# A new slot plan for the bare first batch of a fused attention and mixture-of-experts kernel

## What was changed

Slots before FIRST become 121 (from 149), and BARE is written out by hand. Maxima, joins and the turned rows go by four units (half of the queries, four heads) and not by two; scores of a unit begin 24 slots after the maxima began (39 before) and 8 after its join. In the bare batch the first 24 maxima use two pairs of banks, the others the two banks of one pair singly, with one reduction for each bank; scores alternate between two pairs; probabilities have three buffers for two; the value projections and the last q unit stand in halves beside the first maxima. Four tail tiles (heads to gate input) stand in the slots of the last scores, four after them. 28 weight splits stand before FIRST and 20 behind it (31 and 17 before). Clearing `kz` and the high half of `wqkv` move from VectorE and ScalarE to GpSimd. Queries and keys are laid out so that one transfer places two of three row groups (4 transfers for a unit of half a projection; 12 for a pair of them before), and the first maxima wait for one half of q and k alone. BESIDE follows the same units: its scores begin at slot 62 (78 before), its sums at 177 (180).

```diff
-FIRST = 149
+FIRST = 121
+QK_ORDER = ((0, 0), (0, 1), (1, 1), (1, 0))
+UNITS = 4
+WIDE = 24
-BARE = plan(front=range(8), lags=(2, 2, 3, 4), qk={8: 0, 9: 1, 12: 2, 13: 3},
-            v={15: (0, 1), 17: (2, 3), 19: (4, 5), 21: (6, 7)}, maxima=16, join=(48, 80), scores=55,
-            heads=(91, 97, 103, 109, 122, 124, 126, 128), hlags=(1, 3, 5, 7),
-            hidden=(120, 122, 124, 126, 131, 133, 135, 137), glags=(1, 3, 5), sums=143, onward=148)
+def bare_plan():
+    half = NPROD // 2
+    v, v_evac = {11: ((0, 0, NPROD),)}, {12: (0,)}
+    qk = {7: ((0, 0, NPROD),), 8: ((1, 0, NPROD),), 11: ((2, 0, NPROD),)}
+    qk_evac = {8: 0, 9: 1, 12: 2}
+    for n, u in enumerate((1, 2, 3, None, 4, 5, 6, 7)):
+        k = 13 + 3 * n
+        if u is None:
+            qk[k], qk[k + 1], qk_evac[k + 2] = ((3, 0, half),), ((3, half, NPROD),), 3
+        else:
+            v[k], v[k + 1], v_evac[k + 2] = ((u, 0, half),), ((u, half, NPROD),), (u,)
+    first, last = 37, range(105, 109)
...
+        maxima={13 + i: i for i in range(MAXIMA)}, join=table(29 + 16 * u for u in range(UNITS)),
+        scores={first + i: i for i in range(PAIRS)}, values={first + 2 * i + 3: i for i in range(STEPS)},
+        copy={first + 16 * u + 17: u for u in range(UNITS)},
+        heads=table((78, 81, 84, 90, *last)), project=table((79, 82, 85, 91, *moved(last, 1))),
...
+        x1=table((83, 86, 89, 95, *moved(last, 3))), hnorm=table((85, 88, 91, 97, *moved(last, 4))),
+        hturn=table((87, 92, 94, 103, *moved(last, 4))), hsplit=table((88, 93, 95, 104, *moved(last, 5))),
+        gate=table((106, 107, 108, 109, *moved(last, 6))), sums=115, onward=119)
...
-              v={16: (0, 1), 17: (2, 3), 33: (4, 5), 34: (6, 7)}, maxima=38, join=(70, 102), scores=78,
-              heads=(114, 121, 128, 135, 150, 154, 158, 162), hlags=(2, 3, 5, 6),
-              hidden=(146, 150, 154, 158, 162, 166, 170, 174), glags=(2, 3, 5), sums=180, onward=185)
+                     v={16: (0, 1), 17: (2, 3), 33: (4, 5), 34: (6, 7)}, maxima=38, scores=62,
+                     heads=(103, 110, 117, 124, 147, 151, 155, 159), hlags=(2, 3, 5, 6),
+                     hidden=(143, 147, 151, 155, 159, 163, 167, 171), glags=(2, 3, 5), sums=177, onward=182)
-SPLIT_SLOT = {(9 + 17 * n // 5 if n < 24 else 91 + 7 * (n - 24) if n < 31 else FIRST + 2 + 11 * (n - 31) // 5): n
-              for n in range(NSPLIT)}
+SPLIT_SLOT = {(9, 10, 12)[n] if n < 3 else 13 + 16 * (n - 3) // 5 if n < 25 else 112 + 2 * (n - 25) if n < 28
+              else FIRST + 1 + 2 * (n - 28): n for n in range(NSPLIT)}
...
     def max_bank(b, i):
-        return PAIR[0] if b or i % 2 else EXPERT[0]
+        return PAIR[0] if b else (0, 2)[i % 2] if i < WIDE else EXPERT[0]
     def score_bank(b, i):
-        return EXPERT[0] if b == 0 and i >= PAIRS // 2 and i % 2 else S_BANK
+        return PAIR[1] if b or i % 2 == 0 else PAIR[0]
+    def probs_at(b, i):
+        return p32[:, i % 2] if b else p32_0[:, i % 3]
...
         def maxima(b, i):
             if i == 0:
                 pe.wait_ge(front_lo, (b + 1) * TT)
+                pe.wait_ge(qk32_ready, b * 4 + 2)
+                pe.wait_ge(qk_placed[0], (b + 1) * 64)
+                pe.wait_ge(qk_placed[1], (b + 1) * 64)
+            if i == 8:
+                pe.wait_ge(qk_placed[2], (b + 1) * 64)
+            if i == 32:
+                pe.wait_ge(qk_placed[3], (b + 1) * 64)
...
         def scores(b, i):
+            if i % 16 == 0:
+                pe.wait_ge(m_placed[u], (b + 1) * 32)
+            if b and i:
+                pe.wait_ge(exp_done, b * PAIRS + i)
+            elif b == 0 and i >= 2:
                 pe.wait_ge(exp_done, i - 1)
```

More of the change, by code:

```diff
@@ L57 @@
     qk_evac: dict
[L58 removed]
     v: dict
+    v_evac: dict
     maxima: dict
@@ L75 @@
     onward: int
[L78 to L88, removed]
-    return Plan(
[L90 to L96, removed]
@@ new lines, in moved @@
+def moved(slots, by):
+    return table(k + by for k in slots)
+def bare_plan():
[10 more added lines that the diff above has]
+    first, last = 37, range(105, 109)
+    return Plan(
+        stats=table(range(8)), norm=table(range(1, 9)), turn=table((2, 3, 4, 5, 6, 8, 9, 10)),
+        high=table((3, 4, 5, 6, 7, 9, 10, 11)), low=table(range(4, 12)), qk=qk, qk_evac=qk_evac, v=v, v_evac=v_evac,
+        maxima={13 + i: i for i in range(MAXIMA)}, join=table(29 + 16 * u for u in range(UNITS)),
+        scores={first + i: i for i in range(PAIRS)}, values={first + 2 * i + 3: i for i in range(STEPS)},
+        copy={first + 16 * u + 17: u for u in range(UNITS)},
+        heads=table((78, 81, 84, 90, *last)), project=table((79, 82, 85, 91, *moved(last, 1))),
+        y_evac=table((79, 82, 85, 91, *moved(last, 1))), y_norm=table((81, 84, 87, 93, *moved(last, 2))),
+        x1=table((83, 86, 89, 95, *moved(last, 3))), hnorm=table((85, 88, 91, 97, *moved(last, 4))),
+        hturn=table((87, 92, 94, 103, *moved(last, 4))), hsplit=table((88, 93, 95, 104, *moved(last, 5))),
+        gate=table((106, 107, 108, 109, *moved(last, 6))), sums=115, onward=119)
@@ new lines, in beside_plan @@
+def beside_plan(front, lags, qk, v, maxima, scores, heads, hlags, hidden, glags, sums, onward):
+    return Plan(
+        stats=table(front), norm=moved(front, lags[0]), turn=moved(front, lags[1]), high=moved(front, lags[2]),
+        low=moved(front, lags[3]), qk={k: ((n, 0, NPROD),) for n, k in enumerate(qk)}, qk_evac=moved(qk, 1),
+        v={k: tuple((u, 0, NPROD) for u in us) for k, us in v.items()}, v_evac=v,
+        maxima={maxima + i: i for i in range(MAXIMA)}, join=table(maxima + 16 * u + 16 for u in range(UNITS)),
+        scores={scores + i: i for i in range(PAIRS)}, values={scores + 2 * i + 2: i for i in range(STEPS)},
+        copy={scores + 16 * u + 16: u for u in range(UNITS)}, heads=table(heads), project=moved(heads, hlags[0]),
+        y_evac=moved(heads, hlags[1]), y_norm=moved(heads, hlags[2]), x1=moved(heads, hlags[3]), hnorm=table(hidden),
+        hturn=moved(hidden, glags[0]), hsplit=moved(hidden, glags[1]), gate=moved(hidden, glags[2]), sums=sums,
+        onward=onward)
@@ L194, in program @@
     ot = [small(f"ot{i}", [P, 2, P], F16) for i in range(2)]
-    ms = [small(f"ms{i}", [P, 2, P], F16) for i in range(2)]
+    ms = small("ms", [P, 2, 2, P], F16)
     KINDS = ("x", "y", "x1", "o")
@@ L250, in program @@
     qk_split = sem("qk_split")
-    qk_stored = [sem(f"qk_stored{i}") for i in range(2)]
-    qk_placed = [sem(f"qk_placed{i}") for i in range(2)]
+    qk_stored = [sem(f"qk_stored{i}") for i in range(4)]
+    qk_placed = [sem(f"qk_placed{i}") for i in range(4)]
     v_mm = sem("v_mm")
@@ L260, in program @@
     mlo_done = sem("mlo_done")
-    m_stored = [sem(f"m_stored{i}") for i in range(2)]
-    m_placed = [sem(f"m_placed{i}") for i in range(2)]
+    m_stored = [sem(f"m_stored{u}") for u in range(UNITS)]
+    m_placed = [sem(f"m_placed{u}") for u in range(UNITS)]
     st_ready = sem("st_ready")
@@ L337, in evacuated, with y_bank, oo_bank, y_buf @@
             eng.wait_ge(evac_done, job * HALF_JOB + n + 1)
[L339 to L343, removed]
+    def y_bank(b, t):
+        if b:
+            return PAIR[0]
+        return EXPERT[0] if t < 4 else PAIR[t % 2]
+    def oo_bank(b, t):
+        return O_BANK if b and t >= 4 else y_bank(b, t)
+    def y_buf(b, t):
+        if b:
+            return y_a if t < 4 or t % 2 == 0 else y_b
+        return y_b if t % 2 else y_a
+    def qk_bank(b, n):
+        return QKV[n % 2] if b else (0, 1, 7, 7)[n]
+    def v_bank(b, u):
+        return QKV[u % 2 if b else 0]
     def max_bank(b, i):
-        return PAIR[0] if b or i % 2 else EXPERT[0]
+        return PAIR[0] if b else (0, 2)[i % 2] if i < WIDE else EXPERT[0]
     def score_bank(b, i):
-        return EXPERT[0] if b == 0 and i >= PAIRS // 2 and i % 2 else S_BANK
+        return PAIR[1] if b or i % 2 == 0 else PAIR[0]
     def turn_bank(b, t):
-        return EXPERT[0] if b == 0 and t % 2 else TAIL_TP
+        return PAIR[1] if b else EXPERT[0]
+    def probs_at(b, i):
+        return p32[:, i % 2] if b else p32_0[:, i % 3]
     def x_tile(b, t):
@@ L388, in load_wqkv, with store_qk @@
             sp.dma_start(wqkv[:].rearrange("p a c n -> p (a c n)"), scr["wqkv"]).then_inc(wqkv_in, 16)
-        def store_qk(b, half):
-            sp.wait_ge(qk_split, b * 4 + 2 * half + 2)
+        def store_qk(b, n):
+            half, m = QK_ORDER[n]
+            sp.wait_ge(qk_split, b * 4 + n + 1)
             if b:
[L393 to L397, removed]
@@ L399, in place_qk @@
-        def place_qk(b, half):
-            sp.wait_ge(qk_stored[half], (b + 1) * 64)
+                sp.wait_ge(qk_placed[n], b * 64)
+            for i in range(2):
+                sp.dma_start(scr["qk"][m, :, i, :, half * BANK:(half + 1) * BANK], qks[:, 2 * m + i, :]
+                             ).then_inc(qk_stored[n], 16)
+        def place_qk(b, n):
+            half, m = QK_ORDER[n]
```

(134 more changed lines are left out.)

208 lines of the change are left out of this document (115 added, 93 removed).

## What the kernel has to compute

```python
n = layernorm(x)
qk = n @ Wqk.T + bqk                       # 8 heads of 16
v = n @ Wv.T + bv
attn = softmax(einsum('bhqd,bhkd->bhqk', q, k)) / sqrt(128)
x = x + layernorm((attn @ v) @ Wo.T + bo)
h = layernorm(x)
gate = softmax(concat(h, mean|text h| / mean|vision h|) @ gate_w + gate_b)
j = the two best experts of the batch's first token
moe = sum over the two: weight * (act_j(h @ w1[j] + b1[j]) @ w2[j] + b2[j])
out = x + layernorm(moe)
```

## The kernel as it stood

| | before |
|---|---|
| time, median of 3 (us) | 2126.09 (2124.35 to 2128.37) |
| profiled execution: time, span (us) | 2122.1, 2120.1 |
| PE, DVE, ACT, POOL busy share of the span | 92%, 45%, 36%, 23% |
| PE busy, 0 to 280 us, in stretches 60, 60, 40, 40, 40, 40 (us) | 36.43, 33.96, 27.59, 27.96, 26.97, 19.07 |
| granted clock in the same stretches | 0.83, 0.63, 0.83, 0.96, 0.87, 0.62 |
| GB/s moved in the same stretches | 164, 250, 316, 119, 140, 137 |

### Its profile

One profiled execution on the slowest core, in us unless ns is written; L12 is line 12 of the kernel. 1 busy time (PEld: TensorE's weight loads), 2 busy tenths in 40 slices (PEclk: granted clock), 3 DMA queues, 4 the chain that ended last, 5 costly groups with the idle time before them and its releaser, 6 DMA issues.

```text
span 2120.1 us, 26756 instructions
## 1 busy us (share of the span) xinstructions
PE 1956.9 (92%) x10928; PEld 843.1 (40%) x10928; DVE 946.7 (45%) x1417; ACT 762.8 (36%) x900; POOL 485.9 (23%) x580
## 2 busy tenths in 40 slices
PE   5756659999998999999999999999999999999998
PEld 3311334433232454543333455543333454444443
DVE  6863554476412355347523355447623363122122
ACT  4046632212577543220355543220345552220211
POOL 5495647500001242000001252000001252000013
PEclk8779869999999999999999999999999999999999
DMA  5683466521212346221231346320231254212323
GB/s 174 239 294 112 167 215 236 173 121 61 91 61 81 108 158 230 94 85 41 79 122 60 110 149 230 124 85 31 80 130 40 102 178 146 113 60 80 124 84 131
DMA packets 93142, 264.86 MB, mean 125 GB/s; under 512 B 11088, under 2 KB 47184, under 8 KB 84304
## 3 DMA queue, kind: packets, MB, share of 16 engines
q1 hardware_dynamic: 93008, 263.06, 34.7%
HBM read 181.10 MB, written 81.92 MB: 124 GB/s over the span
## 4 chain that ended last, share of the span: by engine, by line
PE 79%; DVE 6%; ACT 6%; POOL 4%; issue 3%; DMA 1%; SPq 1%; POOLq 0%; ACTq 0%; DVEq 0%
PE ps L888 29%; PE ps L899 29%; PE ps L789 5%; PE ps L718 4%; PE ps L774 3%; PE ps L748 3%; ACT p L984 2%; PE ps L731 2%; PE ps L823 1%; POOL xres L632 1%; PE ps L701 1%; PE ps L838 1%; POOL wso L649 1%; ACT L984 1%; ACT L1029 1%
## 5 line engine op out<-in xcount | busy, mean ns | idle before, releaser
L888 PE MATMUL ps<-ht,wring 128*128 128x512 f16 x3072 | 709.0, 383 | 10.4 <-DMA wring<-scr_w 10.4
L899 PE MATMUL ps<-wring,hid 128*128 128x512 f16 x3072 | 700.8, 380 | 0.0
L888 PEld LDWEIGHTS ps<-ht,wring 128*128 128x128 f16 x3072 | 291.3, 99 | 404.4 <-issue 91.7
L899 PEld LDWEIGHTS ps<-wring,hid 128*128 128x128 f16 x3072 | 288.0, 98 | 367.8 <-issue 54.5
L1174 DVE TENSOR_REDUCE mpart<-ps 128x2 f32<-128x1024 f32 x256 | 309.8, 1225 | 183.9 <-PE ps L748 183.2
L984 ACT ACTIVATE p<-ps 128x1024 f32<-128x1024 f32 x256 | 261.0, 1023 | 310.5 <-PE ps L774 310.2
L1301 DVE TENSOR_TENSOR hid<-act,hid 128x512 f16<-128x512 f32 x128 | 98.0, 766 | 448.3 <-ACT hid L1030 448.3
L1029 ACT ACTIVATE act<-ps,b 128x512 f32<-128x512 f32 x128 | 87.7, 685 | 306.6 <-PE ps L888 306.3
L619 POOL TENSOR_TENSOR vare_y<-mv_y,eps 128x1 f32<-128x1 f32 x32 | 6.1, 190 | 806.2 <-DVE mv_y L1126 806.2
L1320 DVE SCALAR_TENSOR_TENSOR zt<-ps,tvs,zt 128x512 f32<-128x512 f32 x128 | 95.4, 745 | 181.0 <-PE ps L899 181.0
L789 PE MATMUL ps<-p,v 128*32 128x512 f32 x1024 | 141.4, 625 | 12.2 <-ACT p L984 12.2
(11 more groups left out here) (132 smaller groups left out, 1584.0 us busy)
## 6 DMA issues: line engine op xcount, KB each, us to landing
wring<-scr_w SPq DMA_DIRECT2D x64, 1024.0 KB, 5.9
scr_w<-wso SPq DMA_DIRECT2D x36, 512.0 KB, 4.9
xa<-in_x SPq DMA_DIRECT2D x32, 512.0 KB, 5.6
xres<-in_x SPq DMA_DIRECT2D x32, 512.0 KB, 4.4
scr_x<-xres SPq DMA_DIRECT2D x32, 512.0 KB, 2.6
scr_z<-zt SPq DMA_DIRECT2D x32, 512.0 KB, 2.6
zt<-scr_z SPq DMA_DIRECT2D x32, 512.0 KB, 4.2
x1b<-scr_x SPq DMA_DIRECT2D x32, 512.0 KB, 3.8
```

The source lines that it names most:

```text
L888: last = pe.matmul(dst, wring[:, slot, c, w, f % 2 * P:(f % 2 + 1) * P], ht[a][:, c, half * BANK:(half + 1) * BANK], start=third == 0 and ...
L899: last = pe.matmul(dst, hid[a][:, c, t * P:(t + 1) * P], wring[:, 2 * dh:2 * dh + 2, c, w, :], start=c == 0 and i == 0, stop=c == DC - 1 a ...
```

## Measured

Slower: a run takes 0.63% more time than it did.

The changed kernel is a little slower: a median of 2139.81 us (2136.27 to 2149.92) against 2127.59 us (2122.13 to 2135.83), a ratio of 1.0063 with a 95% interval of 1.0043 to 1.0084. The profiled execution has a span of 2134.6 us, 14.5 us over the one of before.

A forecast was written before the change was run, and what follows sets the result against it. The bare batch was taken as bound by its order of stages with latencies, the rest unchanged; gains of 40, 8 and 15 us made 63, less GpSimd's share net about 55, giving 2071 us, range 2048 to 2094.

The forecast's parts named there:

- the rest of the program would keep its length: From the first expert matmul on, TensorE streams expert weights with the other batches beside; this part keeps its length.
- three more pieces fit into GpSimd's time there (13 us): Beside the first expert job, three more weight splits, 13 us of GpSimd, fall in a stage with room.
- the rival: Twenty leftover splits finish late, the first job's second layer waits, every later batch stalls 15 us: 2135 us; slower 0.03.
- The sum for the bare batch: Before the experts: 40 us, 8 and 15 earlier, together 63; less what GpSimd takes back, net about 55 us.
- The maxima were to start about 8 us earlier: Start of the bare batch: one half of q and k is enough for the first maxima, about 8 us gained.
- The scores were to begin 24 maxima later, about 32 us: Bare batch, first maxima to first scores: 24 maxima at 1.35 us with value projections beside them, about 32 us.
- A slot with maxima and scores was to take about 1.4 us, bound by VectorE: Bare batch, 40 shared slots: VectorE's 1.22 us a reduction plus overhead, about 1.4 us a slot, 56 us.
- The last 24 score slots with four whole tail tiles were to take about 40 us, by ScalarE: End of the bare batch's scores: 24 slots carry four whole tail tiles on ScalarE, about 40 us.
- The tail behind the values was to shrink by about 15 us: Last values to experts, 64 us before: keeps four tiles of eight and its latency, about 15 us less.
- GpSimd was to take back about 10 us: Before the first tail tile: 25 splits of 4.34 us stand ahead, ending at 157, some 10 us after TensorE could be there.

## Afterwards

### Why the prediction was wrong

It was forecast that the experts would start about 55 us earlier and that the rest of the program would keep its length: 2071 us, and the kernel took 2139.81. Both halves failed. In the profiled executions the experts start 7.8 us earlier, 47 us short of the forecast, and the rest is 22.3 us longer; TensorE idles 30 us more in the first 192 us of the experts and 3.4 us less behind them.

**The main cause of the slowdown is that pieces of the expert weights come late on the one queue that issues all transfers; measured by the kernel's time, the stores of q and k to DRAM are the largest part of it.** The change gave the scratch rows a new order and so each store an outer dimension of two; the two stores of one half of q or k took 7.1 us at a DMA share of 0.13 (about as much as two of sixteen engines). In the first expert job the queue waited 26.8 us for such stores before it went on to the weights, and 3.2 us before the change. Behind it GpSimd waited up to 23.7 us for a piece, and TensorE 13.7 us for a tile of the next batch and 15.9 us for the second layer's weights. With each store made as two plain transfers of 64 rows, nothing else changed, the kernel took 2120.84 us, faster than before (ratio 0.9974).

The stores are not the whole of it. The queue also waited 15.7 us for q and k to be computed, with plain stores as without, and before the change it waited there too; but then all pieces had been sent for, and now three had not. Loading two pieces ahead for one, alone, gave 2129.48 us, with the plain stores 2110.51 us. Seventeen pieces for twenty alone gave 2140.52 us, no gain; with both other edits it was 2098.12 us, 12 us less by the medians, with intervals that overlap. In the first 200 us of the experts TensorE idled 37.7 us with the change, 25.9 with plain stores, 25.4 with two pieces ahead, 33.7 with seventeen pieces, and 7.6 with all three, as before the change: in this stage stores and look ahead weigh about the same, and only all three undo the stall.

**That the rest would keep its length.** This step failed in the first job alone. The way it failed was named: late pieces, and the second layer of the first job waiting for them, at 2135 us; but with a chance of 0.03 for slower, and without its reason. That three more pieces fit into GpSimd's time there (13 us) was right as to GpSimd's room: it idled, for want of data. No term of the sum looked at the queue or priced a transfer, and the shape of the stores stands nowhere in it. That every later batch would stall, as the rival had it, did not happen: behind the first 192 us TensorE idles 32.9 us after and 36.3 before. That its 2135 us came near the measured time is luck: it put the loss on every later batch, and the trace has it in the first job and in the short gain of the bare batch.

**The sum for the bare batch, 63 us of gains less some 8 for GpSimd.** Every gain came out short, by 4.0, 16.7, 9.9, 15.5 and 8.6 us in the order of the paragraphs below, and together they were about 8 us. The two largest are the start of the scores, of which 10.4 us went away with all three edits, and the last 24 score slots, which none of them touched.

**The maxima were to start about 8 us earlier.** They start 4.0 us earlier (59.39 for 63.35). With plain stores and both other edits it is 58.79 us, so the stores are not the reason; it stays open.

**The scores were to begin 24 maxima later, about 32 us.** It is 48.7 us (59.39 to 108.04). The 1.35 us for each maxima unit stood on no row; it came to 2.0 us. TensorE waits 4.4 us for the rows of k at 73.04 us, directly behind such a store, and 4.4 us for the rows of the maxima at 108.04 us. With plain stores alone the scores start at 101.45 us; with all three edits it is 38.3 us (58.79 to 97.07), still more than forecast.

**A slot with maxima and scores was to take about 1.4 us, bound by VectorE.** The 40 slots take 65.9 us (108.04 to the last maxima at 173.98), 1.65 a slot. The mechanism was near, the size off: two reductions of one bank keep VectorE busy for 1.26 us where the pair took 1.22, and it waits 17.1 us for TensorE in these slots. By the order of the rows, the values matmuls, 1.06 us in every second slot, stand ahead of the next maxima:

```profile
127.05 1.28 DVE L1266 TENSOR_REDUCE mpart<-ps 128x1 f32<-128x512 f32 x2
...
127.53 1.06 PE L858 MATMUL ps<-p,v 128*32 128x512 f32 x8
...
128.95 2.48 DVE L1266 TENSOR_REDUCE mpart<-ps 128x1 f32<-128x512 f32 x4 [0.62 <-PE ps L812]
```

The price of a slot also hangs on TensorE's clock, which the sum did not look at: in the execution with two pieces ahead 36 us of these slots ran at a granted clock of 0.52, two slots took 4.82 us for 3.30, and the experts started 10 us later.

**The last 24 score slots with four whole tail tiles were to take about 40 us, by ScalarE.** They take 55.5 us (to 229.47). ScalarE's work was priced rightly, busy 40.39 of the 54.90 us from 174.6 us on, but each tile also goes through TensorE, VectorE and GpSimd in turn, each in its program's order. With the four tiles put behind the scores this stretch took 25.8 us for 55.7, and the experts started 13 us later: the tiles cost 30 us beside the scores, where the forecast gave them about 15 (40 less 24 exponentials of 1.02 us), and in this comparison the placing still gained 13 us.

**The tail behind the values was to shrink by about 15 us.** It shrank by 6.4 (58.0 for 64.4 us). The term took four tiles of eight to be moved. In the kernel before, four tiles were halfway through beside the scores already: their output projections start at 185.27, 194.53, 207.12 and 218.74 us, ahead of the last values at 230.94. Only their second half moved.

**GpSimd was to take back about 10 us, late with its pieces at the first tail tile.** It was not late there: it waited 2.91 us for VectorE's statistics.

**The gain itself was real, and small.** With the stores plain, two pieces ahead and seventeen pieces, the new order takes 2098.12 us, 1.25% under the kernel before, and its first batch is 12.7 us shorter, not 55.

### What to carry to other kernels

When a diff changes the layout of a scratch tensor, read the outer dimension of every transfer that touches it, and look at the share of the DMA engines while one is under way: fewer transfers can be slower ones. Where one in-order queue carries several streams, a wait for one of them is a wait for all; ask what must have been issued before each such wait, and which stage downstream has the least in hand. And take the busy time of the busiest engine as a lower bound of an overlap: here ScalarE's 40 us was right, and the stretch took 55.

### What the runs showed of the hardware

Two stores with an outer dimension of two took 7.1 us together at a DMA share of 0.13; the same bytes in twice as many plain transfers went from issue to placing in 3.97 us at a share of 0.28, where it was 7.69 at 0.11. Three edits to what one queue carries brought 19, 10 and 0 us alone and 42 us together, by the medians; the third alone brought nothing, and about 12 us with the other two in, with intervals that overlap. The same plan of slots, in two executions, ran 36 us at granted clocks of 0.94 and 0.52 and did 169 and 124 matmuls in them.
